# A transformer layer on eight cores: gate and up products between the units of attention, all heads' queries, keys and values made in the stage before, down and output in the last

### What does this kernel compute?

```python
xn = layernorm(x)                                  # x: 4 x 4096 x 2048
# attention: 16 heads, 128 + 64 (rope) wide, values 128 wide, causal
q_c  = rms_norm(xn @ wq_down.T, q_norm_w)          # 1536
q_nope, q_pe = q_c @ wq_up.T, rope(q_c @ wq_rope.T)
kv_c = rms_norm(xn @ wkv_down.T, kv_norm_w)        # 512
k_nope, v = split(kv_c @ wkv_up.T)
k_rope = rope(xn @ wk_rope.T)                      # shared by the heads
p = softmax(causal(concat(q_nope, q_pe) @ concat(k_nope, k_rope).T / sqrt(192)))
s = (p @ v) @ wo.T
# feed-forward, inner width 5632
hdn = silu((xn @ gate_w.T) * gate_s) * ((xn @ up_w.T) * up_s)
out = x + s * silu((hdn @ down_w.T) * down_s)
```

### Which lines change?

The second stage now makes queries, keys and values of all 16 heads, ten pieces each, from three PSUM buffers, evicts them on ACT and DVE in turn, and stores them to DRAM (`qscr`, `kscr`, `vscr`). The attention stage loads a head's tiles from there, has two score buffers instead of three and PV four units later instead of six, and its order of events gets the gate and up products of all 2048 rows: 352 halves of 16 matmuls each, spread in proportion to the product time of the units. Silu there is made of tanh. The hidden tile goes to DRAM (`hscr`). The last stage loads it back, 1024 rows at a time, and has only the down and output products, on eight PSUM banks; their weights are read in f32 and cast by the load.

```diff
-LAG = 6
-NP, NPT, NS = 5, 7, 3
+LAG = 4
+NP, NPT = 4, 6
...
+                for h in range(NH):                       # second stage, PE
...
+                    for k, (kind, cc) in enumerate(PIECES):
+                        m = h * NPC + k
+                        copied(g, m - 3)
...
+                        mm.then_inc(piece_mm, 1)
...
+            def product_time(n):
+                _, i, s_, ns, _ = UNITS[n]
+                w = width(i, s_, ns)
+                return 4 * w + 2 * (w // 128) * 129 + (256 if s_ == ns - 1 else 0)
+
+            def steps():
+                total = sum(product_time(n) for n in range(NU))
+                lead = 4 * product_time(0)
+                ev, done, halves = [], 0, 0
+                for n in range(NU + LAG):
+                    if n < NU:
+                        ev.append(("S", n))
+                        done += product_time(n)
+                    if n >= LAG:
+                        m = n - LAG
+                        ev += [("PV", m), ("merge", m)]
...
+                    due = 2 * NGU * max(0, done - lead) // (total - lead) if n < NU + LAG - 1 else 2 * NGU
...
+                    while halves < due:
+                        ev.append(("G" if halves % 2 == 0 else "U", halves // 2))
+                        halves += 1
+                return ev
...
+                        if n >= 2:                        # attention, PE, before a unit's scores
+                            g.wait_ge(act_done, EXP[n - 2])
...
+                    elif ev_[0] in ("G", "U"):            # attention, PE
+                        u = ev_[1]
+                        i, hf = u // 4, u % 4
+                        if ev_[0] == "G":
+                            g.wait_ge(gu_in[i % 2], 32 * (i // 2 + 1))
+                            g.wait_ge(xc_in[hf], 16)
+                            g.wait_ge(tg_set, u)
+                            bk, W = ps_g, gw[i % 2]
+                        else:
+                            g.wait_ge(h_set, u)
+                            bk, W = ps_u, uw[i % 2]
+                        for dc in range(NDC):
+                            mm = e.matmul(bk[:], W[:, dc * 128:(dc + 1) * 128], xc[hf][:, dc * 512:(dc + 1) * 512],
+                                          start=(dc == 0), stop=(dc == NDC - 1))
+                        mm.then_inc(gu_mm, 1)
...
+                for g2 in range(2):                       # last stage, SP
+                    for j in range(11):
+                        if g2 == 1:
+                            used(g, 33 + j)
+                        e.dma_start(out=hdn[:, j * 4096:(j + 1) * 4096],
+                                    in_=hscr[g2 * 128:(g2 + 1) * 128, j * 4096:(j + 1) * 4096]).then_inc(hd2_in[j], 16)
...
+                for q in range(4, 88):                    # last stage, POOL
+                    used(g, q - 4)
+                    load_dw(e, q)
+                    if (q - 4) % 11 in (1, 3, 5, 6):
+                        load_wo((q - 4) // 11, (1, 3, 5, 6).index((q - 4) % 11))
```

More of the change, by code:

```diff
@@ L539, in a_scalar, with head_tiles @@
                 e.nop().then_inc(stage_done, 1)
[L541 to L546, removed]
+        cctx = gctx.enter_context(ExitStack())
+        sbc = lambda n, sh, d: cctx.enter_context(nc.sbuf_tensor(n, sh, d))
+        kk, vv, qn, qp = [None] * 2, [None] * 2, [None] * 2, [None] * 2
+        gw, uw = [None] * 2, [None] * 2
+        def head_tiles(i):
+            kk[i] = sbc(f"kk{i}", [128, S], BF16)
+            vv[i] = sbc(f"vv{i}", [128, 32 * VS], BF16)
+            qn[i] = sbc(f"qn{i}", [128, OWN], BF16)
+            qp[i] = sbc(f"qp{i}", [128, OWN], BF16)
+            gw[i] = sbc(f"gw{i}", [128, D], BF16)
+            uw[i] = sbc(f"uw{i}", [128, D], BF16)
+        head_tiles(0)
+        pads_set, hd_in, gu_in = sem("pads_set"), sems("hd_in", 2), sems("gu_in", 2)
         with ExitStack() as ctx:
@@ new lines, in build @@
+            qst = [sb(f"qst{z}", [128, 512], BF16) for z in range(2)]
+            stg = [sb(f"stg{k}", [128, 1024], BF16) for k in range(6)]
+            stv = [sb(f"stv{k}", [128, 8 * VS], BF16) for k in range(4)]
+            ps_r = [ps(f"ps_r{i}", [128, 512], F32) for i in range(2)]
+            ps_p = [ps(f"ps_p{i}", [128, 1024], F32) for i in range(3)]
+            csq_in, wqr_in, qp_out = sem("r_csq_in"), sems("r_wqr_in", 4), sems("r_qp_out", 2)
+            kv_in, wup_in, st_out = sems("r_kv_in", 8), sems("r_wup_in", 2), sems("r_st_out", 10)
@@ new lines, in landing, with load_head @@
+            def landing(m):
+                k = m % NPC
+                src = ps_p[m % 3]
+                if k < 6:
+                    return stg[k][:], src[:]
+                return r3(stv[k - 6][:], 8)[:, :, 0:128], r3(src[:], 8)
+            def load_head(e, h):
+                rows = slice(h * 128, (h + 1) * 128)
+                i = h % 2
+                e.dma_start(out=qn[i][:], in_=qscr[rows, :]).then_inc(hd_in[i], 16)
+                for z in range(2):
+                    row = ((h // 4) * 2 + z) * 128 + 32 * (h % 4)
+                    e.dma_start(out=qp[i][z * 32:(z + 1) * 32, :], in_=qpscr[row:row + 32, :]).then_inc(hd_in[i], 16)
+                e.dma_start(out=kk[i][:], in_=kscr[rows, :]).then_inc(hd_in[i], 16)
+                e.dma_start(out=vv[i][:], in_=vscr[rows, :]).then_inc(hd_in[i], 16)
@@ L582, in r_gp @@
-                for u in range(16):
+                e.memset(qp[0][64:128, :], 0.0).then_inc(pads_set, 1)
+                g.wait_ge(pads_set, 1)
+                for h in range(NH):
                     for z in range(2):
[L584 to L590, removed]
@@ new lines, in r_gp @@
+                    if 1 <= h < NH - 1:
+                        g.wait_ge(piece_mm, h * NPC)
+                        e.dma_start(out=wup[(h + 1) % 2][:], in_=wup_d[(h + 1) * 128:(h + 2) * 128, :]).then_inc(
+                            wup_in[(h + 1) % 2], 16)
+                    if h == NH - 3:
+                        for k in range(NPC):
+                            g.wait_ge(st_out[k], 16)
+                        load_head(e, 0)
+                load_gu(e, 0)
+                g.wait_ge(wup_in[0], 16 * 8)
@@ L835, in b_tensor, with r_vec @@
                                                       start=(r == 0), stop=(r == NRKV - 1))
-                        mm.then_inc(piece_done, 1)
-                    elif e_[0] == "S":
-                        n = e_[1]
+                        mm.then_inc(piece_mm, 1)
+                g.wait_ge(rot_mm, 2 * NH)
+                g.wait_ge(piece_mm, NPC * NH)
+                e.nop().then_inc(stage_done, 1)
+            @blk.vector
+            def r_vec(e):
+                g = Gate(e)
+                e.wait_ge(stage_done, ENGINES)
+                for k in range(4):
+                    e.memset(stv[k][:], 1.0).then_inc(ones_v, 1)
+                g.wait_ge(ones_v, 4)
+                g.wait_ge(csq_in, 32)
+                for h in range(NH):
+                    c = h % 4
+                    cc, ss = cq[:, c * 512:(c + 1) * 512], sn[:, c * 512:(c + 1) * 512]
+                    E, O = ps_r
+                    g.wait_ge(rot_out, 2 * h)
+                    g.wait_ge(rot_mm, 2 * h + 1)
+                    e.tensor_tensor(rp[0][:], E[:], cc, ALU.mult).then_inc(rot_set, 1)
+                    e.tensor_tensor(rp[3][:], E[:], ss, ALU.mult).then_inc(rot_set, 1)
+                    g.wait_ge(rot_mm, 2 * h + 2)
+                    e.tensor_tensor(rp[1][:], O[:], ss, ALU.mult).then_inc(rot_set, 1)
+                    e.tensor_tensor(rp[2][:], O[:], cc, ALU.mult).then_inc(rot_set, 1)
+                    for k in range(1, NPC, 2):
+                        m = h * NPC + k
+                        dst, src = landing(m)
+                        g.wait_ge(st_out[k], 16 * h)
+                        g.wait_ge(piece_mm, m + 1)
+                        e.tensor_copy(dst, src).then_inc(dve_copy, 1)
+                g.wait_ge(rot_set, 4 * NH)
+                g.wait_ge(dve_copy, NPC * NH // 2)
+                e.nop().then_inc(stage_done, 1)
@@ new lines, in r_scalar @@
+            @blk.scalar
+            def r_scalar(e):
+                g = Gate(e)
+                e.wait_ge(stage_done, ENGINES)
+                e.dma_start(out=cq[:], in_=csq_d[0:128, :]).then_inc(csq_in, 16)
+                e.dma_start(out=sn[:], in_=csq_d[128:256, :]).then_inc(csq_in, 16)
+                g.wait_ge(ones_v, 4)
+                for h in range(NH):
+                    for k in range(0, NPC, 2):
+                        m = h * NPC + k
+                        dst, src = landing(m)
+                        g.wait_ge(st_out[k], 16 * h)
+                        g.wait_ge(piece_mm, m + 1)
+                        e.activation(dst, src, AF.Copy).then_inc(act_copy, 1)
+                g.wait_ge(act_copy, NPC * NH // 2)
+                g.wait_ge(csq_in, 32)
+                e.nop().then_inc(stage_done, 1)
@@ new lines, in build, with load_dw, width, b_sync @@
```

(247 more changed lines are left out.)

534 lines of the change are left out of this document (118 added, 416 removed).

### Where does the old version spend its time?

How to read it: one execution, slowest core, us unless ns; L and a number is a source line. 1 busy time by engine, 2 the same in 40 slices (tenths; PEclk the granted TensorE clock), 3 DMA queues, 4 the chain that set the end, 5 groups by cost and what they waited for, 6 DMA issues and landing times.

```text
span 4241.6 us, 60554 instructions; the slowest of 8 cores (4190.5 to 4241.6 us)
## 1 busy us (share of the span) xinstructions
PE 3700.4 (87%) x22128; PEld 1890.2 (45%) x22128; DVE 1479.6 (35%) x3106; ACT 1188.0 (28%) x1591; POOL 536.3 (13%) x743
## 2 busy tenths in 40 slices
PE   0787678878889888888599999997999999999898
PEld 0333334555555555555344444443444444444343
DVE  1444434767777777678401111000001111100000
ACT  1222203656666666567301000000000101000000
POOL 0221122111111111111111111000000000000001
PEclk9898889999999999999899999998999999999999
DMA  9544453887888888877887787865554444436554
GB/s 187 133 116 126 123 135 64 127 111 127 128 136 130 128 126 142 117 130 131 172 126 118 125 135 122 183 192 203 180 179 110 75 75 80 76 79 190 184 185 141
DMA packets 783216, 566.77 MB, mean 134 GB/s; under 512 B 689744, under 2 KB 698192, under 8 KB 773072
## 3 DMA queue, kind: packets, MB, share of 16 engines
q1 hardware_dynamic: 711840, 318.04, 36.6%
q0 software_dynamic: 42288, 171.46, 23.1%
q10 hardware_dynamic: 28800, 73.41, 5.8%
HBM read 499.34 MB, written 73.40 MB: 135 GB/s over the span
## 4 chain that ended last, share of the span: by engine, by line
PE 64%; DVE 14%; DMA 13%; issue 5%; ACT 3%; SPq 1%; POOL 0%; DVEq 0%; ACTq 0%; POOLq 0%
PE bk L1065 26%; PE bk L1080 13%; DVE nmx L888 9%; PE bk L1098 5%; PE ps_s L821 4%; DMA pt<-pp 3%; PE ps_mm L361 3%; DMA dw<-d 2%; DMA xt<-xn 2%; PE ps_kv L361 2%; DMA uw<-upP 2%; PE ps_r L606 2%; PE ps_s L851 2%; PE ps_s L854 2%; PE ps_s L833 2%
## 5 line engine op out<-in xcount | busy, mean ns | idle before, releaser
L927 ACT ACTIVATE pp<-ps_s,bia,scq 128x1024 bf16<-128x1024 f32 (+3 forms) x640 | 686.2, 1075 | 363.6 <-DVE bia L891 161.9
L888 DVE TENSOR_REDUCE nmx<-ps_s 128x1 f32<-128x1024 f32 (+3 forms) x640 | 676.5, 1057 | 310.8 <-PE ps_s L854 195.9
L1065 PE MATMUL bk<-xc,gw 128*128 128x512 bf16 x2816 | 645.2, 383 | 49.6 <-DMA uw<-upP 46.2
L1080 PE MATMUL bk<-dw,hdn 128*128 128x512 bf16 x2816 | 619.0, 382 | 47.0 <-DMA dw<-d 45.5
L1065 PE MATMUL bk<-xc,uw 128*128 128x512 bf16 x2816 | 636.5, 379 | 0.0
L1116 DVE SCALAR_TENSOR_TENSOR hdn<-bk,us_s,sg 128x512 bf16<-128x512 f32 x176 | 131.9, 751 | 1143.1 <-PE bk L1065 1060.1
L1065 PEld LDWEIGHTS bk<-xc,gw 128*128 128x128 bf16 x2816 | 276.8, 99 | 390.8 <-issue 66.0
L1080 PEld LDWEIGHTS bk<-dw,hdn 128*128 128x128 bf16 x2816 | 276.2, 98 | 387.9 <-issue 63.3
L1151 ACT ACTIVATE sg<-bk,gs_s 128x512 f32<-128x512 f32 x176 | 120.8, 687 | 1111.2 <-PE bk L1065 1065.5
L1065 PEld LDWEIGHTS bk<-xc,uw 128*128 128x128 bf16 x2816 | 275.5, 98 | 332.3
L871 PE MATMUL ps_o<-vv,pt 128*128 128x129 bf16 x4352 | 358.8, 221 | 72.0 <-DMA pt<-pp 67.4
(11 more groups left out here) (100 smaller groups left out, 2734.6 us busy)
## 6 DMA issues: line engine op xcount, KB each, us to landing
dw<-d SPq DMA_DIRECT2D x176, 512.0 KB, 4.8
gw<-gateP POOLq DMA_DIRECT2D x88, 512.0 KB, 6.4
uw<-upP POOLq DMA_DIRECT2D x88, 512.0 KB, 9.0
xb<-xk ACTq DMA_DIRECT2D x32, 1024.0 KB, 6.0
wo_s<-wo SPq DMA_DIRECT2D x16, 2048.0 KB, 9.0
d<-downP POOLq DMA_DIRECT2D x44, 512.0 KB, 12.2
xo<-xk ACTq DMA_DIRECT2D x64, 256.0 KB, 4.5
out<-xo ACTq DMA_DIRECT2D x64, 256.0 KB, 5.9
```

The costliest lines, as they stand in the source:

```text
L888: e.tensor_reduce(nmx[n % 8][:], r3(buf(e_)[:], 2)[:, :, 0:w], AX.XY, ALU.max, negate=True)._wait_ge(sc_done, n + 1).then_inc(max_set, 1)
L927: e.activation(r3(pp[n % NP][:, 0:2 * w], 2), r3(buf(e_)[:], 2)[:, :, 0:w], AF.Exp, bias=bia[n % 8][:], scale=scq[:, i:i + 1])._wait_ge(bi ...
L1065: mm = e.matmul(bk[pr * 2 + z][:], W[u_i % 2][:, dc * 128:(dc + 1) * 128], xc[hf][:, dc * 512:(dc + 1) * 512], start=(dc == 0), stop=(dc = ...
L1080: mm = e.matmul(bk[tt][:], hdn[:, ic * 1024 + hf * 512 + tt * 128: ic * 1024 + hf * 512 + (tt + 1) * 128], dw[q % 3][:, (ic % 4) * 512:(ic ...
```

### How fast was the old version?

| | us |
|---|---|
| median of three runs (lowest to highest) | 4277.33 (4274.8 to 4715.01) |
| the profiled execution's own time | 4243.12 |
| its span, slowest core | 4241.6 |
| PE busy / DVE busy / ACT busy / POOL busy | 3700.4 / 1479.6 / 1188.0 / 536.3 |
| first rotated-query product starts | 588.4 |
| first piece of attention starts, last PV product starts | 680.2, 2060.4 |
| first gate product starts, last output product starts | 2094.5, 4221.0 |

### What was expected?

PE was taken to bound the kernel in the feed-forward, less so in attention. Winning 300 us of its idle time and clock, less 150 given back, was said to leave about 160: 4,115 us, range 4,030 to 4,205.

### What happened to the run time?

Faster: a run takes 2.9% less time than it did.

| | before | after |
|---|---|---|
| median, us (lowest to highest) | 4276.07 (4259.22 to 4715.01) | 4149.95 (4141.67 to 4482.17) |
| ratio, 95% interval | 1 | 0.9711 (0.9669 to 0.9754) |
| span of the slowest core, us | 4241.6 | 4140.1 |
| PE busy, us (share of the span) | 3700.4 (87%) | 3647.2 (88%) |
| granted clock, median of each die | 0.963, 0.964 | 0.961, 0.956 |

The kernel became 2.9% faster. The medians lie 126 us apart, the spans of the profiled executions 101.5 us. In some executions of every kernel one die runs at a lower granted clock and takes some per cent longer (the 4,715 and 4,482 us above); the ratios leave these out, and the traces are read on cores where it did not happen. The granted clock is TensorE's mean clock as a share of its upper level, 2.4 GHz; the lower level, 1.2 GHz, is 0.50.

The account below looks back on a forecast made before the run.

Parts of the forecast that it names:

- main term: In attention, PE's idle 11% of 1,384 us, about 150 us, should mostly go as halves fill its waits.
- idle in attention: About 150 us won; given back: 35 without a half between short units, 40 late transposes, 25 loading gate-product rows.
- idle behind attention: Up and down weight waits, 46.2 and 45.5 us, and a 30 us gap go; 35 us returns at last stage's start.
- idle in the second stage: 15 us given back for the second stage's first weights and keys, whose evictions are short beside its products.
- clock, or busy time: Some 30 us won in attention from a clock that stays at its upper level.
- The forecast's reason: In attention, mostly one 3.5 us half between uses of a score buffer, longer than maximum and exp together.
- the gap before the gate products: Behind attention, a gap of some 30 us was to go, counted besides the waits for up and down weights.
- 40 us for transposes that come late: In attention, 40 us given back because the delay is now four units.
- slower case: Transposes queue behind head, gate and up loads, PE stalls, last stage's casting loads lag: about 4,400 us; chance of slower 0.06.
- the likely one: Whole kernel: faster, predicted at 4,115 us with a gain of about 160 us; chance of faster 0.77.

### Why was the prediction right in its direction and range, and where its steps failed?

**The main cause.** Most of the time was won behind attention, and little in it. On core 3, whose records are complete in both traces and whose span fell from 4241.6 to 4109.3 us, PE idled 116 us behind attention before and 30 after: the waits for up and down weights, 46.2 and 45.5 us, are gone, and one of 25.5 us for the first part of the hidden tile stands in their place. In attention PE idled 178 us before and 165 after. The forecast's main term was that the idle time of attention, about 150 us, should mostly go; in net it did not, because what the waits for score buffers gave back, 78 us, went to the waits for transposes, 73 us more.

What the forecast expected and what core 3 shows:

| PE's time | forecast, us | core 3, us |
|---|---|---|
| idle in attention | 150 - 35 - 40 - 25 = 50 less | 13 less |
| idle behind attention | 46.2 + 45.5 + 30 - 35 = 87 less | 86 less |
| idle in the second stage | 15 more | 4 more |
| clock, or busy time | 30 less by the clock | 32 less, and not by the clock |
| first stage, not changed | 0 | 5 less |
| sum | 152 less | 132 less |

The forecast's terms add up to a gain of 150 us, where it says 160.

**What the place of the gate and up products does.** They take the place that the products of queries, keys and values had before, and fill the same waits. The forecast's reason held: a half, 16 matmuls of a gate or up product, takes 3.5 us and is longer than the maximum and the exp of a unit together, so a score buffer is free when its turn comes. The waits for these buffers fell from 100.7 us to 22.3, where 35 had been allowed. And the place is needed: with all gate and up products put behind the last unit, and everything else as changed, the kernel took 1.077 of the time of before; with them between the units 0.9711. Alone, the 640 units of attention took 1,407 us and PE was busy in 900 of them; mixed, PE was busy 99.31 of 100 us between two head loads. But the saving behind attention is in the kernel with the products at the end as well, 31 us idle there instead of 116, so it does not come from the mixing. The mixing keeps attention from losing more than that saving brings.

The Trainium skill (Perfetto Trace Analysis, Optimization Strategy) says that stages with different busiest engines may gain from being interleaved. These two runs agree, 1.077 against 0.9711; in the units alone DVE was the busiest engine, 1,015 us, and in the gate and up products PE.

**What came by luck.** The longest of the waits for up weights, 33.7 us, is the gap before the gate products that the forecast added to them as 30 us: it was counted twice. Counted once, the forecast for the time behind attention is 57 us. The measured 86 came mostly because some 16 us of idle time under no listed wait went too, and the hidden tile cost 25.5 us where 35 had been allowed. The idle time of attention before was also larger than forecast, 178 us over the whole stage where 150 came from one stretch of 400 us. The second stage waited 7.9 us for its keys' inputs besides the 23.6 us that its first weights took before the change too; 15 us had been allowed.

**The term that was too small.** The forecast put 40 us for transposes that come late. On the slowest core PE waited 162.3 us for them: 30.8 at the stage's start, where 25 us had been set aside for loading the gate product's rows, and 131.5 later. On core 3 they were 140.0 us, against 67.4 before. The forecast named the loads of heads only in its slower case; they cost in the likely one as well. With the loads of heads 2 to 15 left out, 37.3 us of the 131.5 stayed and the kernel took 4,033 us beside 4,246 of before, where the change stands at about 4,123 by its ratio of 0.9711. With a head's bytes loaded in eleven parts, one every two units, instead of in one burst, the ratio was 0.9599; with the product with the values (PV) six units behind the scores again instead of four, 0.9537: both the burst and the shorter delay share in it.

The Trainium skill (Trainium Kernel Development and Optimization, Key Constraints) says that transfers issued from different engines' queues run on the same 16 DMA engines. The trace agrees: the transposes are issued from SP and the head loads from POOL, and issuing one transpose took 1.2 us in the middle and up to 8.3 us in the 30 us of a head load.

**The steps that failed.** The first is the main term: the idle time of attention did not go in net, since the likely case had nothing for the delay of the transposes by the head loads. The second is the clock: some 30 us were forecast from a clock that stays at its upper level. The mean granted clock did not rise: 0.963 and 0.964 on the two dies before, 0.961 and 0.956 after. It was 1.00 in 100 us between two head loads and 0.83 in the 40 us around one: after a wait of 10 us for a transpose it was 0.50 for the next 5 us, and two score products took 1.06 us instead of 0.59. With the head loads left out it was 0.99 in the stage.

**What the busy share hides.** On core 3 PE's busy time fell from 3700.4 to 3668.7 us, with the same 22,128 products and no higher clock. A product of 512 columns is recorded with 379 ns and they follow each other at some 216 ns, so the last 163 ns of a product that a wait follows count as busy too. PE's listed waits in attention were 215 before and 56 after, which makes an estimated 26 us of the 32. So a part of what the waits cost stands in the busy time, and the 13 us by which attention's idle time fell are too few by about as much. The Trainium skill (Trainium Kernel Development and Optimization, Performance Expectations) calls matmul busy time a bad metric for how close a kernel is to roofline, because matmuls are pipelined; 379 ns recorded at a distance of 216 ns are this case's figures for that.

**What stays open.** Which part of the change removed the idle time behind attention: the gate and up weights read once, the missing casts to DRAM or the order of the loads. The 30.8 us at the start of the attention stage, where 8 MB of rows are loaded beside the first head at 290 GB/s in all while the first transposes wait, were read from the trace only; no run took them away. Nor was it tried whether the long delay of PV and the spread loads add up.

### What carries over to other kernels?

Products that need no other engine belong between units whose chain runs over several engines; price the place by the waits of the lone chain, here 505 us, not by busy shares. But ask what stood there before: here one filler took the place of another, which won little at that place, and most of the gain was what the stages behind no longer waited for. The transfers that feed such a chain within a few microseconds were delayed here by large loads issued at one point, 131.5 us of waits beside 37.3 without these loads; so try such loads in parts, and leave the chain its delay when the units get longer. And count what a new store and load between stages does to the transfers that PE waits for, not only its own bytes.

### What was not expected of the hardware?

A transpose between SBUF tiles, whose issue takes 1.2 us in the middle, took up to 8.3 us to issue while the 2,848 KB of a head were loading from another queue, and PE stood for one for up to 14 us behind the stage's start. And one wait of 10 us cost more than itself: PE came back at the lower of its two clock levels, with 1.06 us for what takes 0.59 us at the upper.
